# Softmax of two attention layers: exponentials taken on transposed scores in place of transposing the exponentials

## The chip, the cores and the metric

One core of a Trainium2 chip runs the whole kernel. The metric is the device time of one execution in microseconds; the time before is the median of 3 runs.

## The reference

A batch of 64 sequences of 128 tokens with 128 features (`x`), and a context of 77 tokens per sequence, go through four layers of which the change touches the first two. Layer 0 has one attention head over all 128 features, with the context as keys, then a tiny MLP with 4 hidden units, and an attention of the result over itself; layer 1 is a linear attention:

```python
scores = einsum('bqd,bkd->bqk', q, k) * D ** -0.5
probs = softmax(scores, axis=-1)
out = einsum('bqk,bkd->bqd', probs, v)
```

Softmax 0 has the normed `x` as queries (128) and the normed context as keys (77). Softmax 1 has the same tensor, the normed output of the MLP, as queries and keys (128 x 128), so that its matrix of scores is symmetric before the maximum of a row is subtracted. Layers 2 and 3 are larger: four attentions of 16 heads, a mixture of 8 experts with 512 hidden units each, and a feed-forward network.

## The kernel before, in words

Four sequences make a group, so there are 16 groups. The kernel is a pipeline of passes: a pass works on up to five groups at once, each in another stage. Two passes fill the pipeline: in them stage `n` (layers 0 and 1 of one group) runs, but no experts. The next 14 passes have both: one written out before the loop, 13 in a hardware loop (`Fori`). The last 3 passes, behind the loop, have no stage `n`. Within a pass each engine has one queue of instructions in a fixed order. That order is written by hand in `TURNS`, a string per engine whose letters say which of four lists comes next: `h` the heavy one (experts `in{e}_{half}`, `out{e}_{half}`, then the 16-head attentions `score`, `max`, `turned`, `weigh`, `copy`, `back`), `x` the projections, norms and sums, `l` the layers 0 and 1, `i` the inputs. A generator per list yields the name of a phase and then issues its instructions. A name without a `yield` in the generator of an engine leaves its place in that engine's order empty. All waits between engines are semaphores, and `at()` works out the count that a wait needs.

The order in which the phases around the change stand in the loop:

- TensorE: `scores0`, `kv_a`, `out0_1`, (`max0`), `kv_b`, `in2_0`, `scores0_t`, `n31_turn`, `in2_1`, `out1_0`, `values0`, `out1_1`, `hidden0`, `in3_0`, ... `in4_0`, `scores1`, `in4_1`, (`max1`), `proj3`, `scores1_t`, `query3`, `out3_0`, `values1`, `out3_1`, `in5_0`, ... `linear`, ... `out7_1`, `score1_0`, `score1_1`. The names in brackets are empty places before.
- ScalarE: `in1_1`, `x_turn`, `kv_a`, `max0`, `kv_b`, `in2_0`, (`scores0_t`), `in2_1`, `values0`, ... `in4_0`, `max1`, (`scores1_t`), `in4_1`, `in5_0`, `proj3`, `x1_turn`.
- VectorE: `scores0`, `scores0_t`, `values0`, ... `scores1`, `out1_1`, `scores1_t`, `values1`, `x1_turn`, `x1_elu`, `linear`, `l1_norm`, ... `score1_0`.

An expert half `in{e}_{half}` is two groups of three f16 matmuls of 512 columns on TensorE (L1219 to L1221), each followed by one gelu on ScalarE (L745). TensorE may write the bank of hidden chunk k only when gelu k - 1 is done. `out{e}_{half}` is 8 f32 matmuls of 128 columns (L1230). On VectorE every expert is added to `x_s3` (L965).

Softmax 0 goes as follows. TensorE writes the scores of four sequences into the PSUM bank `Z` (called `turned_bank` in the profile, as `O` is `weighed_bank`), queries on partitions. VectorE reduces the maximum with its sign changed (L868) and scales it into `shift0` (L871). ScalarE takes four exponentials, one per sequence, each with its column of `shift0` as bias (L686). TensorE turns the four results (four transposes, keys on partitions), VectorE copies them from PSUM to `p0` (L874), and TensorE weighs the values with them (L1175). The sum of a softmax comes from a column of ones in the values. Softmax 1 is the same with `max1` (L894), `shift1` (L896), `e1` (L703), four transposes, `p1` (L899) and L1200. All transposes stand under L1132, the line of the helper `turn`; those of the softmaxes are the ones that read `e`. Exponentials and gelus need different tables in ScalarE: a switch is an ACT_TABLE_LOAD, which the compiler puts ahead of the first activation of the other kind.

In the two fill passes TensorE has nothing else to do while the layers run.

Of the kernel before, what the change touches and what calls it, by code (L numbers as in the profile page):

```python
# [11 lines left out]
ACT = mybir.ActivationFunctionType  # L12
ALU = mybir.AluOpType
AX = mybir.AxisListType

P = 128
D = 128
T = 128
C = 77
GROUP = 4  # L20
# [139 lines left out]
def alone(stream):  # L160
# [20 lines left out]
    s0=1, max0=1, shift0=1, e0=1, p0_t=1, p0=1, hpre=1, h_steps=2, h_in=1, h=1, h_t=1, h_t_sb=1,  # L181
    cross=1, cross_g=1, s1=1, max1=1, shift1=1, e1=1, p1_t=1, p1=1, l1_pv=1, pv1_steps=3, x1=1,
# [10 lines left out]
def build(nc, a, out, steps):  # L193
    with ExitStack() as ctx:
        def sb(name, shape, dt=F32):
            return ctx.enter_context(nc.sbuf_tensor(name, shape, dt))

        S = {n: ctx.enter_context(nc.semaphore(n)) for n in PER}
# [39 lines left out]
        def at(g, name, count=None):  # L238

            count = PER[name] if count is None else count  # L240
            count += g.lead * PER[name] + START.get(name, 0)
            return g.values.get(PER[name] * g.stride, count) if g.values else g.step * PER[name] + count
# [39 lines left out]
        O, Z, X = psum[0], psum[1], psum[2:4]  # L282
# [5 lines left out]
        fc1_b = sb("fc1_b", [P, 4])  # L288
        fc2_aug = sb("fc2_aug", [5, D])
# [7 lines left out]
        expert_id = sb("expert_id", [P, EXPERTS])  # L297
        ident = sb("ident", [P, P])
# [33 lines left out]
        class Moments:  # L332
            def __init__(self, s):
# [16 lines left out]
        l_hat, l_feat = sb("l_hat", [P, GROUP, D]), sb("l_feat", [P, N])  # L350
# [8 lines left out]
        p0 = sb("p0", [C, N])  # L359
        h_t = sb("h_t", [5, N])  # L360
        p1 = sb("p1", [P, N])
        x1_phi = sb("x1_phi", [P, N])
        l1_sum = p1[:].rearrange("p (b d) -> p b d", b=GROUP)
        norm1_f = sb("norm1_f", [P, GROUP * C])
# [5 lines left out]
        max0 = sb("max0", [P, GROUP])  # L370
        shift0 = sb("shift0", [P, GROUP])
        e0 = sb("e0", [P, GROUP, C])
        h_rden = sb("h_rden", [P, GROUP])
        h_mul = sb("h_mul", [P, GROUP, 4])
        h_in = sb("h_in", [P, GROUP, 4])
        h = sb("h", [P, GROUP, 5])
        cross_g = sb("cross_g", [P, GROUP, D])
        cross_hat = sb("cross_hat", [P, GROUP, D + 1])
        max1 = sb("max1", [P, GROUP])
        shift1 = sb("shift1", [P, GROUP])  # L380
        e1 = sb("e1", [P, GROUP, T])
        pv1_rden = sb("pv1_rden", [P, GROUP])
        skip = sb("skip", [P, GROUP, D])
        x1 = sb("x1", [P, GROUP, D])
# [23 lines left out]
                 (fc1_b[:], a["fc1_b"]), (fc2_aug[:], a["fc2_aug"])]  # L408
# [15 lines left out]
        def seq_keys(b, nk):  # L424
            return slice(b * nk, (b + 1) * nk)

        def seq_tok(b):
            return slice(b * T, (b + 1) * T)
# [223 lines left out]
        def _(act):  # L652
# [10 lines left out]
            def layers(g):  # L663
# [20 lines left out]
                act.wait_ge(S["shift0"], at(g, "shift0"))  # L684
                for b in range(GROUP):
                    last = act.activation(e0[:, b, :], Z[:, seq_keys(b, C)], ACT.Exp, bias=shift0[:, b:b + 1],  # L686
                                          scale=D ** -0.5)
                last.then_inc(S["e0"], 1)
                yield "kv_b"
                act.wait_ge(S["kv"], at(g, "kv", 2))  # L690
                act.activation(kv[:, 3, :], O[:, 0:D + 1], ACT.Copy).then_inc(S["kv_sb"], 1)
                yield "values0"
# [8 lines left out]
                act.wait_ge(S["shift1"], at(g, "shift1"))  # L701
                for b in range(GROUP):
                    last = act.activation(e1[:, b, :], Z[:, seq_tok(b)], ACT.Exp, bias=shift1[:, b:b + 1],  # L703
                                          scale=D ** -0.5)
                last.then_inc(S["e1"], 1)
# [121 lines left out]
        def _(dve):  # L827
# [36 lines left out]
            def layers(g):  # L864
# [5 lines left out]
                dve.wait_ge(S["max0"], at(g, "max0"))  # L870
                dve.tensor_scalar(shift0[:], max0[:], D ** -0.5, None, ALU.mult).then_inc(S["shift0"], 1)  # L871
                yield "scores0_t"
                dve.wait_ge(S["p0_t"], at(g, "p0_t"))
                dve.tensor_copy(p0[:], Z[0:C, :]).then_inc(S["p0"], 1)  # L874
# [12 lines left out]
                cross = by_seq(O)  # L887
# [7 lines left out]
                dve.wait_ge(S["max1"], at(g, "max1"))  # L895
                dve.tensor_scalar(shift1[:], max1[:], D ** -0.5, None, ALU.mult).then_inc(S["shift1"], 1)  # L896
                yield "scores1_t"
                dve.wait_ge(S["p1_t"], at(g, "p1_t"))
                dve.tensor_copy(p1[:], Z[:]).then_inc(S["p1"], 1)  # L899
# [229 lines left out]
        def _(pe):  # L1129
            def turn(dst, src, n=P, width=P):  # L1130
                for b in range(GROUP):
                    last = pe.transpose(dst[0:width, b * n:(b + 1) * n], src(b), ident[0:n, 0:n])  # L1132
                return last

            def layers(r):
                g = r.n
# [27 lines left out]
                last.then_inc(S["kv"], 1)  # L1164
                yield "kv_b"
# [3 lines left out]
                pe.wait_ge(S["e0"], at(g, "e0"))  # L1169
                turn(Z, lambda b: e0[:, b, :], P, C).then_inc(S["p0_t"], 1)  # L1170
# [21 lines left out]
                last.then_inc(S["s1"], 1)  # L1192
                yield "scores1_t"
                pe.wait_ge(S["e1"], at(g, "e1"))
                turn(Z, lambda b: e1[:, b, :]).then_inc(S["p1_t"], 1)
                yield "values1"
                pe.wait_ge(S["cross_g"], at(g, "cross_g"))
# [300 lines left out]
def laid_out(inputs):  # L1498
# [18 lines left out]
    f32 = np.float32  # L1517
# [29 lines left out]
    def repeat(v):  # L1547
        return np.broadcast_to(v, (P, *v.shape))
# [15 lines left out]
        "expert_id": repeat(np.arange(EXPERTS, dtype=f32)),  # L1564
    }
# [15 lines left out]
```

## Time and profile before

| | |
|---|---|
| median of 3 runs | 2895.61 us (2889.97 to 2904.61) |
| profiled execution, own time | 2895.61 us |
| its span | 2893.7 us, 72843 instructions |
| mean granted clock of TensorE | 0.925 |
| TensorE matmuls | busy 2450.4 us (85%), 28224 records |
| TensorE weight loads | 1706.0 us (59%) |
| VectorE | 1572.3 us (54%), 4577 instructions |
| ScalarE | 1590.1 us (55%), 2443 instructions |
| GpSimd | 558.9 us (19%) |
| DMA | mean 29 GB/s |

Busy shares are averages over passes of some 164 us, in which the first 60 us (experts and layers 0 and 1) and the rest (attentions) have different limits. The records of matmuls overlap: each is shown until its result is written, so the distance from one start to the next, the pitch, tells what a matmul costs in a row of them, and the mean duration does not.

### The profile page before, as it was taken

To read this page: it belongs to the slowest core of one execution; us is meant where nothing else is said; L and a number is where in the kernel's file an instruction comes from. 1 tells how busy PE (TensorE), PEld (TensorE's weight loads), DVE (VectorE), ACT (ScalarE), POOL (GpSimd) and SP (SyncE) were. 2 spreads that over 40 slices of the span, in tenths; PEclk is the share of its full clock that TensorE was granted. 3 is DMA by queue.
4 is the path that set the end of the run, shared out by engine and by line. 5 is a ranking of instruction groups with operands and counts; after the bars stand their busy time and mean duration, and the time that the engine had idled before them with its cause. 6 is when DMAs were issued, how large, how long until landed. Compare 5 with 4: busy or idle time off the path is not lost. (4 is left out here: it accounts for less than half of the span.)

```text
span 2893.7 us, 72843 instructions
## 1 busy us (share of the span) xinstructions
PE 2450.4 (85%) x28224; PEld 1706.0 (59%) x28224; DVE 1572.3 (54%) x4577; ACT 1590.1 (55%) x2443; POOL 558.9 (19%) x726
## 2 busy tenths in 40 slices
PE   3647889898989889898989989898988989898975
PEld 2434656575756656575656657575665657564643
DVE  3253546656474656656474655647375665635232
ACT  1325555656666665656665655656556565644442
POOL 3111112221222222221122222121122222121111
PEclk9568889999999999999999999998999999997976
DMA  2100011101010111111020110101011110110000
GB/s 110 33 16 19 16 34 28 33 19 32 23 43 23 28 35 32 28 23 32 23 43 23 28 33 23 32 21 41 23 30 36 28 33 19 32 28 17 17 20 16
DMA packets 103791, 84.85 MB, mean 29 GB/s; under 512 B 15000, under 2 KB 102681, under 8 KB 102937
## 3 DMA queue, kind: packets, MB, share of 16 engines
q1 hardware_dynamic: 103449, 79.91, 11.8%
q8 instruction: 261, 4.28, 0.6%
q14 instruction: 81, 0.66, 0.1%
HBM read 14.21 MB, written 4.19 MB: 6 GB/s over the span
## 5 line engine op out<-in xcount | busy, mean ns | idle before, releaser
L977 DVE TENSOR_REDUCE smax<-by_query_banks 128x8 f32<-128x616 f32 (+1 forms) x512 | 516.1, 1008 | 304.9 <-PE by_query_banks L1293 302.5
L763 ACT ACTIVATE probs<-by_key_banks 77x1024 f32<-77x1024 f32 (+1 forms) x512 | 518.7, 1013 | 216.1 <-PE by_key_banks L1315 213.9
L1230 PEld LDWEIGHTS by_key_banks<-moe_w,hid 128*128 128x128 f32 x4096 | 478.2, 192 | 21.0 <-issue 7.2
L1230 PE MATMUL by_key_banks<-moe_w,hid 128*128 128x128 f32 x4096 | 483.4, 275 | 0.0
L745 ACT ACTIVATE hid<-by_query_banks,cols 128x512 f32<-128x512 f32 x512 | 337.5, 687 | 260.4 <-PE by_query_banks L1221 258.9
L1363 PE MATMUL weighed_bank<-probs,values 128*32 128x128 f32 x8192 | 356.3, 296 | 3.1 <-ACT probs L763 2.2
L1293 PE MATMUL by_query_banks<-k_int,q_int 32*128 32x128 f16 (+1 forms) x4096 | 197.4, 219 | 143.4 <-DVE smax L977 100.8
L1293 PEld LDWEIGHTS by_query_banks<-k_int,q_int 32*128 32x128 f16 x4096 | 117.6, 98 | 311.8 <-issue 203.5
L1363 PEld LDWEIGHTS weighed_bank<-probs,values 128*32 128x32 f32 x8192 | 206.8, 115 | 92.6 <-issue 40.7
L1219 PE MATMUL by_query_banks<-moe_hi,moe_w_hi 128*128 128x512 f16 x512 | 199.6, 390 | 60.9 <-issue 45.1
L1315 PE MATMUL by_key_banks<-q_int,k_int 32*128 32x128 f16 x4096 | 218.1, 229 | 6.3 <-ACT probs L763 6.0
L529 POOL TENSOR_TENSOR light_var_eps<-light_mean_var,ln_eps 128x4 f32<-128x4 f32 x96 | 26.9, 280 | 994.8 <-DVE light_mean_var L834 994.8
L758 ACT ACTIVATE m_sb<-turned_bank 16x128 f16<-16x128 f32 x256 | 68.0, 266 | 263.6 <-PE turned_bank L1345 262.0
L1220 PE MATMUL by_query_banks<-moe_lo,moe_w_hi 128*128 128x512 f16 x512 | 199.4, 389 | 0.0
L1221 PE MATMUL by_query_banks<-moe_hi,moe_w_lo 128*128 128x512 f16 x512 | 199.1, 389 | 0.0
L1376 PE MATMUL turned_bank<-ident,o_sb 128*128 128x128 f32 x1024 | 172.5, 293 | 8.0 <-DVE o_norm L986 8.0
L965 DVE SCALAR_TENSOR_TENSOR x_s<-by_key_banks,gates,x_s 128x128 f32<-128x128 f32 x512 | 143.5, 342 | 48.2 <-PE by_key_banks L1230 46.6
L768 ACT ACTIVATE o_sb<-weighed_bank 128x512 f32<-128x512 f32 x256 | 151.1, 590 | 8.1 <-PE weighed_bank L1363 7.8
L655 ACT ACTIVATE feat<-light_bank,cols 128x512 f32<-128x512 f32 x80 | 62.2, 777 | 168.7 <-PE light_bank L1132 166.8
L1315 PEld LDWEIGHTS by_key_banks<-q_int,k_int 32*128 32x128 f16 x4096 | 124.0, 97 | 50.8 <-issue 43.9
L1376 PEld LDWEIGHTS turned_bank<-ident,o_sb 128*128 128x128 f32 x1024 | 113.8, 145 | 64.2 <-issue 59.3
L529 POOL TENSOR_TENSOR layers_var_eps<-layers_mean_var,ln_eps 128x4 f32<-128x4 f32 x32 | 6.5, 202 | 719.2 <-DVE layers_mean_var L834 719.2
(232 smaller groups left out, 3897.9 us busy)
## 6 DMA issues: line engine op xcount, KB each, us to landing
q_int<-q_nat SPq DMA_DIRECT2D x256, 128.0 KB, 2.7
k_int<-k_nat SPq DMA_DIRECT2D x128, 128.0 KB, 2.7
k_int<-k_nat SPq DMA_DIRECT2D x128, 77.0 KB, 2.3
x_tok<-in_x SPq DMA_DIRECT2D x17, 256.0 KB, 3.0
q_int<-m_sb SPq DMA_DIRECT2D x256, 4.0 KB
out<-res SPq DMA_DIRECT2D x16, 256.0 KB, 2.3
ctx_tok<-in_ctx SPq DMA_DIRECT2D x17, 154.0 KB
hid<-in_moe_w SPq DMA_DIRECT2D x1, 2048.0 KB
```

What stands on the lines that cost most here:

```text
L745: act.activation(hidden[e % 2][:, c, :], A[c % 2], ACT.Gelu, bias=col(f"moe_b1_{e}_{c}")).then_inc(S["gelu"], 1)
L763: act.activation(probs[h % 2][0:nk], by_key[0:nk], ACT.Exp, scale=DH ** -0.5)\
L768: act.activation(o_sb[h % 2][:], O[:], ACT.Copy).then_inc(S["o_sb"], 1)
L977: dve.tensor_reduce(smax[h // 2 % 2][:, pair, :], scores, AX.X, ALU.max, negate=True)\
L1219: pe.matmul(A[c % 2], moe_w1[0][:, e, c, :], moe_hi[:], start=True, stop=False)
L1220: pe.matmul(A[c % 2], moe_w1[0][:, e, c, :], moe_lo[:], start=False, stop=False)
L1221: pe.matmul(A[c % 2], moe_w1[1][:, e, c, :], moe_hi[:], start=False, stop=True)\
L1230: last = pe.matmul(B[e % 2][:, seq_tok(b)], hidden[e % 2][:, c, seq_tok(b)], moe_w2[:, e, c, :], start=(c == 0), stop=(c == CHUNKS - 1))
L1293: done = pe.matmul(A[k][:, seq_keys(b, nk)], x.q_int[rows_of(i), j, seq_tok(b)], x.k_int[rows_of(i), j, seq_keys(b, nk)], start=not CAUSAL ...
L1315: done = pe.matmul(B[k][:, seq_tok(b)], x.k_wide[rows_of(i), at_keys:at_keys + T], x.q_int[rows_of(i), j, seq_tok(b)], start=not CAUSAL[m] ...
L1363: last = pe.matmul(O[VW * b:VW * b + VW, i * T:(i + 1) * T], x.v_wide[:, b, at_head:at_head + VW], probs[h % 2][:, k, seq_tok(b)], start=T ...
L1376: last = pe.transpose(Z[:, i * T:(i + 1) * T], o_sb[h % 2][:, i * T:(i + 1) * T], ident[:])
```

## The change

The exponentials are not turned any more. The maximum is turned instead, a 128 x 4 tile: `max0` (128 queries by 4 sequences, negative) is turned by one transpose into `Z[0:4]` and copied by ScalarE to `max0_t` (4 x 128). Then TensorE computes the scores a second time with keys on partitions (the two operands change roles), and adds to each of them the maximum of its query by a second matmul into the same bank: `pick_seq[:, b, :]` is a 4 x 128 matrix with ones in row b, so that its product with `max0_t` repeats row b of it on all key partitions. ScalarE takes one exponential over all four sequences, with no bias, from PSUM straight to `p0`. Softmax 1 is changed in the same way, with `max1` turned into the bank `O` (hence the wait on `cross_g`, moved up from `values1`). VectorE loses both scalings and both copies. `pick_seq` is one more small load at the start. The argument `dynamic_dma_scratch_size=4096` is dropped. `TURNS` is not changed: the new phases `max0`, `max1` on TensorE and `scores0_t`, `scores1_t` on ScalarE fill places that were empty.

The diff, without the tile declarations and the counts in `PER`:

```diff
@@ act, layers
                 yield "max0"
-                act.wait_ge(S["shift0"], at(g, "shift0"))
-                for b in range(GROUP):
-                    last = act.activation(e0[:, b, :], Z[:, seq_keys(b, C)], ACT.Exp, bias=shift0[:, b:b + 1],
-                                          scale=D ** -0.5)
-                last.then_inc(S["e0"], 1)
+                act.wait_ge(S["max0_t"], at(g, "max0_t"))
+                act.activation(max0_t[:], Z[0:GROUP, 0:P], ACT.Copy).then_inc(S["max0_sb"], 1)
                 yield "kv_b"
...
+                yield "scores0_t"
+                act.wait_ge(S["s0_t"], at(g, "s0_t"))
+                act.activation(p0[:], Z[0:C, :], ACT.Exp, scale=D ** -0.5).then_inc(S["p0"], 1)
...
                 yield "max1"
-                act.wait_ge(S["shift1"], at(g, "shift1"))
-                for b in range(GROUP):
-                    last = act.activation(e1[:, b, :], Z[:, seq_tok(b)], ACT.Exp, bias=shift1[:, b:b + 1],
-                                          scale=D ** -0.5)
-                last.then_inc(S["e1"], 1)
+                act.wait_ge(S["max1_t"], at(g, "max1_t"))
+                act.activation(max1_t[:], O[0:GROUP, 0:P], ACT.Copy).then_inc(S["max1_sb"], 1)
+                yield "scores1_t"
+                act.wait_ge(S["s1_t"], at(g, "s1_t"))
+                act.activation(p1[:], Z[:], ACT.Exp, scale=D ** -0.5).then_inc(S["p1"], 1)
@@ dve, layers
-                dve.wait_ge(S["max0"], at(g, "max0"))
-                dve.tensor_scalar(shift0[:], max0[:], D ** -0.5, None, ALU.mult).then_inc(S["shift0"], 1)
-                yield "scores0_t"
-                dve.wait_ge(S["p0_t"], at(g, "p0_t"))
-                dve.tensor_copy(p0[:], Z[0:C, :]).then_inc(S["p0"], 1)
...
-                dve.wait_ge(S["max1"], at(g, "max1"))
-                dve.tensor_scalar(shift1[:], max1[:], D ** -0.5, None, ALU.mult).then_inc(S["shift1"], 1)
-                yield "scores1_t"
-                dve.wait_ge(S["p1_t"], at(g, "p1_t"))
-                dve.tensor_copy(p1[:], Z[:]).then_inc(S["p1"], 1)
@@ pe, layers
+                yield "max0"
+                pe.wait_ge(S["max0"], at(g, "max0"))
+                pe.transpose(Z[0:GROUP, 0:P], max0[:], ident[:]).then_inc(S["max0_t"], 1)
                 yield "kv_b"
...
                 yield "scores0_t"
-                pe.wait_ge(S["e0"], at(g, "e0"))
-                turn(Z, lambda b: e0[:, b, :], P, C).then_inc(S["p0_t"], 1)
+                pe.wait_ge(S["max0_sb"], at(g, "max0_sb"))
+                for b in range(GROUP):
+                    pe.matmul(Z[0:C, seq_tok(b)], norm1_f[:, seq_keys(b, C)], l_feat[:, seq_tok(b)],
+                              start=True, stop=False)
+                    last = pe.matmul(Z[0:C, seq_tok(b)], pick_seq[:, b, 0:C], max0_t[:], start=False, stop=True)
+                last.then_inc(S["s0_t"], 1)
...
+                yield "max1"
+                pe.wait_ge(S["cross_g"], at(g, "cross_g"))
+                pe.wait_ge(S["max1"], at(g, "max1"))
+                pe.transpose(O[0:GROUP, 0:P], max1[:], ident[:]).then_inc(S["max1_t"], 1)
                 yield "scores1_t"
-                pe.wait_ge(S["e1"], at(g, "e1"))
-                turn(Z, lambda b: e1[:, b, :]).then_inc(S["p1_t"], 1)
+                pe.wait_ge(S["max1_sb"], at(g, "max1_sb"))
+                for b in range(GROUP):
+                    pe.matmul(Z[:, seq_tok(b)], l_feat[:, seq_tok(b)], l_feat[:, seq_tok(b)], start=True, stop=False)
+                    last = pe.matmul(Z[:, seq_tok(b)], pick_seq[:, b, :], max1_t[:], start=False, stop=True)
+                last.then_inc(S["s1_t"], 1)
                 yield "values1"
-                pe.wait_ge(S["cross_g"], at(g, "cross_g"))
                 pe.wait_ge(S["p1"], at(g, "p1"))
@@ laid_out
+        "pick_seq": np.repeat(np.eye(GROUP, dtype=f32)[:, :, None], T, 2),
@@ kernel
-    nc = bacc.Bacc("TRN2", target_bir_lowering=False, num_devices=1, dynamic_dma_scratch_size=4096)
+    nc = bacc.Bacc("TRN2", target_bir_lowering=False, num_devices=1)
```

## Rows read from the trace of the kernel before

**Rows 1.** busy times by stretch: us, PE, PEld, DVE, ACT, POOL, TensorE's clock, DMA share

```profile
128.00:160.00 32.00, 18.02 (x76) 14.29 (x76) 8.57 (x34) 8.74 (x20) 4.06 (x5) 0.53 0.16 38
...
1260.00:1290.00 30.00, 29.47 (x216) 23.84 (x215) 19.36 (x69) 18.37 (x28) 6.04 (x7) 1.00 0.01 1
```

**Rows 2.** timeline of TensorE at softmax 0 of a steady pass (columns: start us, us)

```profile
1244.12 1.95 PE L1230 MATMUL by_key_banks<-moe_w,hid 128*128 128x128 f32 x16
...
1245.90 0.39 PE L1167 MATMUL weighed_bank<-ctx_tok,ctx_phi 77*128 77x129 f32 x2
...
1246.13 0.38 PE L1219 MATMUL by_query_banks<-moe_hi,moe_w_hi 128*128 128x512 f16 x1
...
1247.42 0.60 PE L1132 MATMUL turned_bank<-ident,e 128*77 128x128 f32 x4
...
1247.86 0.60 PE L1132 MATMUL light_bank<-ident,hat 128*128 128x128 f32 x4
...
1249.32 0.39 PE L1219 MATMUL by_query_banks<-moe_hi,moe_w_hi 128*128 128x512 f16 x1 [0.86 <-ACT hid L745]
```

**Rows 3.** timeline of ScalarE in the same stretch

```profile
1247.29 1.28 ACT L745 ACT_TABLE_LOAD   x1
...
1248.58 1.27 ACT L745 ACTIVATE hid<-by_query_banks,cols 128x512 f32<-128x512 f32 x2
```

**Rows 4.** timeline of TensorE at softmax 1 of that pass

```profile
1266.80 0.68 PE L1402 MATMUL light_bank<-ctx_kept,mats 128*128 128x308 f32 x2
...
1268.01 0.66 PE L1132 MATMUL turned_bank<-ident,e 128*128 128x128 f32 x4 [0.53 <-ACT e L703]
...
1268.50 1.02 PE L1404 MATMUL light_bank<-feat,mats 128*128 128x512 f32 x2
```

**Rows 5.** timelines of VectorE and ScalarE in that stretch

```profile
1265.70 0.69 DVE L894 TENSOR_REDUCE max<-turned_bank 128x4 f32<-128x512 f32 x1 [1.66 <-PE turned_bank L1191]
...
1266.81 1.14 ACT L703 ACTIVATE e<-turned_bank,shift 128x128 f32<-128x128 f32 x4
...
1268.70 0.69 DVE L899 COPY p<-turned_bank 128x512 f32<-128x512 f32 x1 [0.96 <-PE turned_bank L1132]
```

**Rows 6.** waits over the span: us in total, times, longest

```profile
PE turned_bank L1132 <- ACT e L703: 12.3, 16, 2.2
...
PE by_query_banks L1219 <- ACT hid L745: 15.6, 25, 1.3
```

**Rows 7.** timelines at `linear` (VectorE) and at `score1_1` (TensorE)

```profile
1282.81 0.16 DVE L921 TENSOR_SCALAR num_den<-weighed_bank 128x3 f32<-128x3 f32 x1 [0.24 <-PE turned_bank L1208]
...
1301.09 0.32 PE L1293 MATMUL by_query_banks<-k_int,q_int 32*128 32x77 f16 x8 [2.00 <-DVE smax L977]
```

**Rows 8.** timeline of the first fill pass, all engines

```profile
23.18 1.96 PE L1157 MATMUL turned_bank<-norm_f,l_feat 128*128 128x77 f32 x8 [0.96 <-ACT l_feat L655]
...
26.56 0.49 ACT L681 ACTIVATE kv<-weighed_bank 128x387 f32<-128x387 f32 x1 [3.52 <-PE weighed_bank L1163]
...
29.88 1.87 PE L1175 MATMUL weighed_bank<-v,p 77*128 77x5 f32 x8 [0.78 <-DVE p L874]
...
44.96 0.69 DVE L894 TENSOR_REDUCE max<-turned_bank 128x4 f32<-128x512 f32 x1 [2.53 <-PE turned_bank L1191]
...
49.08 1.63 PE L1200 MATMUL weighed_bank<-cross_hat,p 128*128 128x129 f32 x6 [0.88 <-DVE p L899]
```

**Rows 9.** groups by shape: busy us, mean ns, idle before

```profile
L758 ACT ACTIVATE m_sb<-turned_bank 16x128 f16<-16x128 f32 x256 | 68.0, 266 | 263.6 <-PE turned_bank L1345 262.0
...
L661 ACT ACTIVATE ctx_phi<-ctx_phi 77x512 f32<-77x512 f32 x17 | 10.7, 628 | 0.2
```

**Rows 10.** timeline of TensorE at `cross` of the steady pass

```profile
1256.92 1.15 PE L1183 MATMUL weighed_bank<-fc_aug,h_t 5*128 5x128 f32 x8
...
1258.00 0.39 PE L1219 MATMUL by_query_banks<-moe_hi,moe_w_hi 128*128 128x512 f16 x1
```

**Rows 11.** timeline of SyncE's DMA issues at the start

```profile
4.15 0.41 SPq L447 DMA_DIRECT2D fc_aug<-in_fc_aug  x1
```

More of the change, by code:

```diff
@@ L180 @@
     ctx_min=1, ctx_exp=1, ctx_phi=1, v0=1, v0_sb=1, kv=2, kv_sb=2,
-    s0=1, max0=1, shift0=1, e0=1, p0_t=1, p0=1, hpre=1, h_steps=2, h_in=1, h=1, h_t=1, h_t_sb=1,
-    cross=1, cross_g=1, s1=1, max1=1, shift1=1, e1=1, p1_t=1, p1=1, l1_pv=1, pv1_steps=3, x1=1,
+    s0=1, max0=1, max0_t=1, max0_sb=1, s0_t=1, p0=1, hpre=1, h_steps=2, h_in=1, h=1, h_t=1, h_t_sb=1,
+    cross=1, cross_g=1, s1=1, max1=1, max1_t=1, max1_sb=1, s1_t=1, p1=1, l1_pv=1, pv1_steps=3, x1=1,
     x_steps=2, skip=1, turn_x1=1,
@@ L297, in build @@
         expert_id = sb("expert_id", [P, EXPERTS])
+        pick_seq = sb("pick_seq", [GROUP, GROUP, T])
         ident = sb("ident", [P, P])
@@ L370, in build @@
         max0 = sb("max0", [P, GROUP])
-        shift0 = sb("shift0", [P, GROUP])
-        e0 = sb("e0", [P, GROUP, C])
+        max0_t = sb("max0_t", [GROUP, P])
         h_rden = sb("h_rden", [P, GROUP])
@@ L379, in build @@
         max1 = sb("max1", [P, GROUP])
-        shift1 = sb("shift1", [P, GROUP])
-        e1 = sb("e1", [P, GROUP, T])
+        max1_t = sb("max1_t", [GROUP, P])
         pv1_rden = sb("pv1_rden", [P, GROUP])
@@ L407, in build @@
         loads = [(cols[:], a["cols"]), (fc1_w[:], a["fc1_w"]), (rows[:], a["rows"]), (mats[:], a["mats"]),
-                 (fc1_b[:], a["fc1_b"]), (fc2_aug[:], a["fc2_aug"])]
+                 (fc1_b[:], a["fc1_b"]), (fc2_aug[:], a["fc2_aug"]), (pick_seq[:], a["pick_seq"])]
         expert_loads = [(router_w[:], a["router_w"]), (router_b[:], a["router_b"]), (expert_id[:], a["expert_id"]),
```

## The prediction

> **What bounds the kernel now.** I read four views, in this order. First the busy time by stretch (length, then busy time and records of each engine, then the granted clock): in the expert half of a steady pass TensorE is busy 29.47 of 30.00 us at clock 1.00, VectorE 19.36 and ScalarE 18.37; in the second fill pass TensorE is busy 18.02 of 32.00 us at clock 0.53 [rows 1]. So there are two regimes: the two fill passes, where the layer runs alone as one chain at half clock, and 14 passes with experts, where TensorE is the bound and only its own records and its gaps count.
>
> Then the timeline of TensorE around each softmax. A line `pe.matmul` in f32 leaves two records, a transpose leaves one: 16 records of an expert's output go from 1244.12 to 1245.90, 0.111 us each [rows 2], so an f32 matmul of 128 moving columns costs 0.223 us and four transposes 0.44 us (1247.42 to 1247.86) [rows 2]. In the first softmax the reader is to see one hole: after the turn of `hat` (four transposes, done by pitch at 1248.30) the next expert input starts at 1249.32, so 1.02 us are lost by pitch (0.86 on the profile's count, which adds the tail of a matmul). ScalarE causes it: a table load at 1247.29, then `hid` from 1248.58 [rows 3]. In the second softmax `proj3` starts at 1266.80; its two records of 308 columns take 308/128 of 0.111 each, 0.53 us, and the turn of `e1` starts at 1268.01: 0.68 us lost [rows 4], because the exponentials run from 1266.81 to 1267.95 [rows 5]. The waits confirm that it repeats: 12.3 us in 16 times for `e1`; the wait on `hid` is 15.6 us in 25 [rows 6].
>
> Last, what follows. `linear` sends its result to VectorE at 1282.81 (VectorE had idled 0.24 us for it); from there VectorE's chain runs up to the first `smax`, and TensorE waits 2.00 us for that at 1301.09 [rows 7]. The path thus goes TensorE, `linear`, VectorE, `score1_1`. What is added on TensorE ahead of `linear` moves all of it; nothing that the change takes from VectorE lies behind 1282.81.
>
> **The change, steady pass, first softmax.** Removed on TensorE: four transposes, 0.44 us. Added: the turn of `max0`, one record, 0.11, and 8 matmuls, 16 records, 1.78 (the weight of 4 rows is bounded further down). `max0` costs no wait: its reduction is over before the expert output that stands ahead of it in TensorE's order, and its copy (4x128; the nearest row, 16x128, takes 0.266 [rows 9]) has the 0.22 of `kv_b` and the 1.29 of `in2_0` as cover. If that cover were gone it would cost 0.3.
>
> The hole goes. ScalarE now does the copy, `kv_b`, and the `in2_0` gelus with the gelu table still in place: `in2_0` now starts at 1246.24, and its chunks of three matmuls (0.215 each, tail 0.38) end at 1247.1 and 1247.7, so the gelus (0.64 each [rows 3]) end by 1248.4. `in2_1` needs just these and is reached at 1249.8. Behind them come the exp table load (1.28), one exponential over 77x512 (0.628 [rows 9]) once the scores end at 1249.5, and the gelu load: `p0` is ready at 1250.4, the `in2_1` gelus at 1253.0. TensorE asks for `p0` at 1252.9 (after `in2_1` 1.29 and `out1_0` 1.78) and for those gelus in `in3_0`, past 1255. So the new wait has 2.5 us of cover. Sum: 0.11 + 1.78 - 0.44 - 1.02 = +0.43 us.
>
> The Trainium skill ("ScalarE: Activation LUTs", What ACT_TABLE_LOAD costs) adds a drain of about 1.38 us to each load. The row has 1.28 for the load and the gelu 0.01 later [rows 3], so the trace does not show it here. By the page `h` would come some 0.3 us late, about +4 us in 14 passes.
>
> **Second softmax.** Removed: four transposes, with an exposed weight load 0.49 (1268.01 to 1268.50 [rows 4]), and the 0.68 wait. Added: the turn of `max1` 0.11 (its reduction ends at 1266.39, `in4_1` at 1266.80 [rows 4, 5]: no wait; were `in4_1` gone it would wait some 0.8), and 16 records, 1.78. The copy runs 1267.1 to 1267.4 beside `proj3`, which now ends at 1267.44: the wait is just met, but the first weight load can no longer run ahead of it. The nearest row is `cross`, also behind a wait on ScalarE: its eight records take 1.08 (1256.92 to 1258.00 [rows 10]) where the pitch gives 0.89. I take these 0.19, and 0 as the lower bound. Sum: 0.11 + 1.78 + 0.19 - 0.49 - 0.68 = +0.91 us. The new scores end at 1269.6 with their tail, `p1` is ready at 1270.3 and wanted after `query3` (two records of 512 columns, 0.89) and `out3_0` (1.78), at 1272.1. The `in4_1` gelus, which ran from 1269.3 before, now queue behind the exponential and the gelu load and end at 1272.8; `in5_0` wants them at 1274.7, 1.9 us later. VectorE loses its two tiny scalings and two copies of 0.69 [rows 5]; it was waiting before them and after them, so this is worth nothing. ScalarE's small exponentials take 1.14 for `e1` [rows 5] and 0.63 after: off the path.
>
> Steady: 1.34 us x 14 = 18.8 us. Bounds: below, no load in the open, 1.15 x 14 = 16. Above, the 1.08 for eight records is not an open load but the price of a short operand (`cross` has 5 rows, `pick_seq` 4 [rows 10]): then the eight `pick_seq` records of each softmax cost 0.19 more, the open load stays too, and the copy shows by 0.1: 1.82 x 14 = 25.5.
>
> **Fill passes.** At half clock a record is 0.223 (eight take 1.96 with their tail [rows 8]). First softmax: `kv` is copied from 26.56 to 27.05, so `kv_b` runs 27.11 to 27.56, then 16 records 3.57 and a tail of 0.2 to 31.3, exponential 0.63, values at 32.05 where they stood at 29.88 [rows 8]: +2.2. Second: the maximum ends at 45.65; turn 0.45, copy 0.27, three hand-overs of 0.05, 16 records 3.57 with first load and tail 0.4, exponential 0.63: 51.2 where 49.08 stood [rows 8]: +2.1. The chain is bare, so all counts: 4.3 x 2 = +8.6 us. Nothing above it beyond 0.5 each (10.6); below, at full clock, 1.8 less each: 1.4.
>
> **The rest.** One more load of 8 KB ahead of the first instruction: an issue takes 0.41 [rows 11]; I take 0.5, between 0 and 2. The scratch size touches no transfer, as all issues are SyncE's: 0. Two semaphore waits more or less per pass lie behind running matmuls: 0.
>
> **Sum**: 18.8 + 8.6 + 0.5 = +27.9 us. The profiled execution took 2895.61 us (span 2893.7, 1.9 around it) and is itself the median of three: 2895.6 + 27.9 = 2923.5, +0.96%. The runs spread from 2889.97 to 2904.61; I put what a measurement can tell at 0.5%, 14.5 us.
>
> **The rivals.**
> *Clock (slower, but less).* The fill chain stood at half clock while TensorE idled much of it [rows 1]; four runs of 16 records, in place of short turns, might bring it to the full one. Then the four runs cost 1.8 less each: +20.7, 2916. For it: TensorE is busier there than it was. Against it: the eight records of the first fill layer and the clock of the second stand at half, and the chain keeps its waits between the runs [rows 1, 8]. Chance 0.12. The Trainium skill ("TensorE: Matmul & The Clock Gate", Part 4: PE-mode transpose) says that transposes do not count as busy for the clock, which points this way; rows cannot part it, as short matmuls and turns alternate in them.
> *Cover fails (slower, more).* If the `in4_1` gelus come over 1.9 us later than I have them, or the `in2_1` ones over 2.5 us, TensorE waits in `in5_0` or `in3_0`. One more microsecond per pass gives +42, 2937. Chance 0.08: no row has ScalarE that late.
> *Absorbed (same).* If the wait of 2.00 us at `score1_1` did not move with `linear`, the 1.34 would vanish in it: +9, 2905. Against it: VectorE waits for `linear` [rows 7]; though by only 0.24. Chance 0.10.
> *VectorE's relief (faster).* The place is VectorE's queue up to `score1_1`. If it never waited for TensorE from 1268 on, the two copies and two scalings (0.69 x 2, and twice the 0.16 of the tiny scaling in rows 7, with gaps 1.9 us) [rows 5, 7] would shorten the 2.00 us wait, and the added matmuls would lie in it: -1.9 x 14 = -27, 2869. It decides where VectorE has under 0 idle before `linear`; it has 0.24 there and 0.96 before the copy it loses [rows 5, 7]. Chance 0.07.
> *The change does not do what it says* (the turn left in place) cannot be: the instructions are other ones.
>
> **How the numbers follow.** Forecast 0.63, the others as above. Its own range is 16 + 1.4 = 17 to 25.5 + 10.6 + 2 = 38, so 2913 to 2934, and 5 us either way for the scatter of a median: 2908 to 2939. The range that leaves out two in ten takes in the clock case and the upper half of the cover case and reaches to the absorbed one: 2904 to 2941. Slower by over 0.5% holds the forecast, clock and cover (0.83, less 0.03 for scatter): 0.80; same: 0.13; faster: 0.07.
>
> **What the profile after would show.** Right: `e1`'s wait and most of `hid`'s at `in2_1` gone; the 19.8 us from the expert output ahead of `kv_b` (its end, 1245.90) to the second maximum (1265.70) grown by 0.4; `query3` 0.9 later behind `scores1`; records of f32 matmuls 512 more in number (8 code lines' worth twice, 32 records x 16), at the pitch of 0.111; the 2.00 us wait unchanged; the values in the fill passes 2.2 and 2.1 later. Wrong: an idle before the new scores or before `in5_0`, a record pitch over 0.13, a first `smax` that comes no later than before, or another clock in the fill passes.

## The result and the profile after

The changed kernel takes 2972.76 us (median of 4 runs, 2969.05 to 2976.30), the kernel before beside it 2892.79. The ratio is 1.0289, with a 95% interval of 1.0259 to 1.0320: 80 us slower, where 28 were forecast. The direction is right and the size is three times the forecast, outside its range.

The page of the profile says: span 2971.0 us (2893.7 before), PE 2549.8 us in 28640 records, which is the 416 more that the change adds (512 of matmuls, 32 turns of maxima, 128 turns fewer), granted clock 0.926 (0.925 before). TensorE is busy as before in a steady pass, and the second fill pass is still at half clock, now with more TensorE work in it (the two stretches, as in [rows 1]: length, busy time and records of PE, PEld, DVE, ACT, POOL, clock, DMA share and GB/s):

```profile
128.00:160.00 32.00, 21.66 (x89) 15.19 (x89) 7.00 (x28) 8.32 (x17) 5.99 (x7) 0.55 0.17 40
...
1312.00:1342.00 30.00, 30.00 (x208) 23.68 (x208) 17.36 (x71) 17.55 (x24) 2.44 (x3) 1.00 0.00 1
```

TensorE at softmax 0 of a steady pass, the answer to [rows 2]:

```profile
1298.26 0.27 PE L1156 MATMUL turned_bank<-ident,max 128*4 128x128 f32 x1
1298.37 0.39 PE L1159 MATMUL weighed_bank<-ctx_tok,ctx_phi 77*128 77x129 f32 x2
...
1299.89 0.38 PE L1163 MATMUL turned_bank<-l_feat,norm_f 128*77 128x128 f32 x2
1300.20 0.44 PE L1165 MATMUL turned_bank<-max_t,pick_seq 4*77 4x128 f32 x2
1300.57 0.44 PE L1163 MATMUL turned_bank<-l_feat,norm_f 128*77 128x128 f32 x2
...
1302.80 0.66 PE L1121 MATMUL light_bank<-ident,hat 128*128 128x128 f32 x4
1303.29 0.38 PE L1221 MATMUL by_query_banks<-moe_hi,moe_w_hi 128*128 128x512 f16 x1
```

The hole ahead of `in2_1` is gone: the expert input at 1303.29 follows without a wait. But the 16 new records take from 1299.89 to 1302.80, 2.91 us, where the forecast had 1.78. Each pair is 0.37 us from the next, not 0.22. And at softmax 1, the answer to [rows 4]:

```profile
1320.86 0.68 PE L1404 MATMUL light_bank<-ctx_kept,mats 128*128 128x308 f32 x2
1321.38 0.49 PE L1196 MATMUL turned_bank<-l_feat 128*128 128x128 f32 x2
1321.80 0.48 PE L1197 MATMUL turned_bank<-max_t,pick_seq 4*128 4x128 f32 x2
1322.21 0.49 PE L1196 MATMUL turned_bank<-l_feat 128*128 128x128 f32 x2
...
1324.71 1.12 PE L1406 MATMUL light_bank<-feat,mats 128*128 128x512 f32 x2
```

Here the 16 records take 3.33 us (1321.38 to 1324.71), 0.42 from pair to pair, and no idle time stands in front of any of them. ScalarE beside it, the answer to [rows 3]: the table loads and exponentials lie where TensorE does not ask for them.

```profile
1300.80 1.28 ACT L690 ACT_TABLE_LOAD   x1
1302.90 0.59 ACT L690 ACTIVATE p<-turned_bank 77x512 f32<-77x512 f32 x1 [0.82 <-PE turned_bank L1165]
1303.51 1.28 ACT L744 ACT_TABLE_LOAD   x1
1304.81 1.26 ACT L744 ACTIVATE hid<-by_query_banks,cols 128x512 f32<-128x512 f32 x2
```

VectorE's rows of that pass cut it into stretches: the first maximum, the second, and `linear`'s result, the answers to [rows 5, 7].

```profile
1295.96 0.48 DVE L867 TENSOR_REDUCE max<-turned_bank 128x4 f32<-128x308 f32 x1 [3.86 <-PE turned_bank L1146]
...
1319.66 0.69 DVE L888 TENSOR_REDUCE max<-turned_bank 128x4 f32<-128x512 f32 x1 [1.67 <-PE turned_bank L1187]
...
1339.12 0.16 DVE L910 TENSOR_SCALAR num_den<-weighed_bank 128x3 f32<-128x3 f32 x1 [0.23 <-PE turned_bank L1210]
```

From the first to the second maximum 23.70 us, where the kernel before has 22.10 in every steady pass; from there to `linear` 19.46, where it has 17.11. In the kernel before these two distances repeat to 0.01 us over the 13 passes of the loop, so they measure the change much more sharply than the whole time does; I use them below as "stretch A" (which holds softmax 0) and "stretch B" (which holds softmax 1). Behind them nothing moved: from `linear` to the first `smax` 17.42 (17.41 before), and `score1_1` still waits for it as in [rows 7]:

```profile
1357.37 0.32 PE L1295 MATMUL by_query_banks<-k_int,q_int 32*128 32x77 f16 x8 [1.97 <-DVE smax L966]
```

Where the 77.3 us between the two spans are, summed over all 16 passes from VectorE's rows:

| stretch | forecast | measured |
|---|---|---|
| A, 14 passes with experts | +6.0 (0.43 each) | +21.9 (1.60 each) |
| B, 14 passes with experts | +12.7 (0.91 each) | +44.4 (2.35 each, and 11.5 in six passes) |
| A and B, two fill passes | +8.6 | +15.0 |
| all else | +0.5 | -4.0 |

### The profile page after: what moved, and what is told of

Its sections match the earlier page's. It is cut to its first block and busy times, and to the rows that moved or that the text cites. A ratio compares the mean times of both kernels' runs of the same rounds, so it can differ in the third digit from the quotient of the medians.

```text
span 2971.0 us, 73548 instructions
## 1 busy us (share of the span) xinstructions
PE 2549.8 (86%) x28640; PEld 1768.4 (60%) x28640; DVE 1544.0 (52%) x4513; ACT 1583.4 (53%) x2379; POOL 557.9 (19%) x726
## 3 DMA queue, kind: packets, MB, share of 16 engines
q1 hardware_dynamic: 103457, 79.92, 11.5%
## 5 line engine op out<-in xcount | busy, mean ns | idle before, releaser
L1232 PEld LDWEIGHTS by_key_banks<-moe_w,hid 128*128 128x128 f32 x4096 | 486.8, 195 | 23.0 <-issue 9.2
L1232 PE MATMUL by_key_banks<-moe_w,hid 128*128 128x128 f32 x4096 | 491.5, 278 | 0.0
```

The lines of the kernel that those rows point to most:

```text
L1232: last = pe.matmul(B[e % 2][:, seq_tok(b)], hidden[e % 2][:, c, seq_tok(b)], moe_w2[:, e, c, :], start=(c == 0), stop=(c == CHUNKS - 1))
```

## The experiments

**Is the comparison steady?** The kernel before, run again under another name, with no edit.

> The kernel before, once more, as a measure of scatter. Every theory expects a ratio of 1.000 within 0.4%; the trace shows how much the clock alone moves the two fill passes and a steady pass between two executions of one program (139.1 us for the second fill pass and 162.8 to 167.0 for the steady ones in the trace at hand).

Ratio 0.9992 [0.9974, 1.0010]. Its stretches A and B are 22.10 and 17.11 again. A difference of 0.2% can be told with ten runs.

**Which softmax?** The changed kernel with one of the two put back as it was. For `e3_only0` (and the other way round for `e4_only1`):

```diff
@@ pe, layers
-                for b in range(GROUP):
-                    pe.matmul(Z[:, seq_tok(b)], l_feat[:, seq_tok(b)], l_feat[:, seq_tok(b)], start=True, stop=False)
-                    last = pe.matmul(Z[:, seq_tok(b)], pick_seq[:, b, :], max1_t[:], start=False, stop=True)
+                turn(Z, lambda b: e1[:, b, :]).then_inc(S["p1_t"], 1)
```

> Softmax 0 as in the changed kernel, softmax 1 as in the kernel before. If the steady passes and the fill passes account for all: 1.6 us x 14 and 3.6 x 2 and 0.7 at the start, +30 us, 2923. By the prediction on record it would have been 0.43 x 14 + 2.2 x 2 + 0.5, +11 us, 2904.

> Softmax 1 as in the changed kernel, softmax 0 as in the kernel before. If passes account for all: 2.36 us x 14 and 4.1 x 2 and 0.7, +42 us, 2935. By the prediction on record 0.91 x 14 + 2.1 x 2 + 0.5, +17.5, 2910. If this and softmax 0 alone sum to some 72 and not to the 80 measured for both, 8 us of the result are neither's (the clock behind the fill passes).

Softmax 0 alone: 1.0115 [1.0079, 1.0152]; stretches A 23.70 and B 17.11. Softmax 1 alone: 1.0208 [1.0171, 1.0246]; A 22.10, B 19.46 in all but one pass of the loop. Their sum, 1.15% + 2.08%, is 2.89% within the intervals; each costs in its stretch what it costs in the changed kernel, and neither spills into the other's stretch. Softmax 0 alone came where it was expected (2921.9 and 2923), softmax 1 alone 11 us above (2946.3 and 2935). Its trace shows 3.3 of them, in two passes whose B is longer than the others'; the rest is not traced.

**What makes a record dear?** Four things differ between the new records and those from which the pitch was read: the operand is short (4 rows), two matmuls accumulate in one place, they wait on ScalarE, and short and long operands alternate. First, the same matmuls with 128 rows, 124 of them zeros:

```diff
-        pick_seq = sb("pick_seq", [GROUP, GROUP, T])
+        pick_seq = sb("pick_seq", [P, GROUP, T])
...
-        max0_t = sb("max0_t", [GROUP, P])
+        max0_t = sb("max0_t", [P, P])
```

> The second operand pair (pick_seq and the turned maximum) is padded with zeros from 4 to 128 rows; the result is the same. Three theories for the pitch of the new scores (0.185 us a record with 77 columns and 0.208 with 128, where 0.111 was forecast). Switch: a weight load is not hidden when it follows a matmul whose operands have another number of rows. Short: a matmul of 4 rows is slow in itself. Accumulate: a matmul that adds to the region which the one right before it has written waits for it. Switch and short both expect 0.111 us a record here, 1.8 us for the 16 records of a softmax in place of 2.91 and 3.33, so 2.6 us less per steady pass, 3.5 less per fill pass, and 1 to 2 more at the start for a load of 256 KB in place of 8: about 2931 us, 1.3% over before. Accumulate expects no change from the changed kernel: 2973.

Ratio 1.0106 [1.0069, 1.0142]: the same number of matmuls, the same accumulation, the same waits, and most of the loss is gone. Stretches A 22.48, B 17.93. The 2915.7 us are 15 below what switch and short expected. A steady pass saves 2.75 us, near the 2.6 expected; beyond that the fill passes save 10.8 us together and not 7, and 11.5 us of B that belong to the clock (further down) are gone. What differs is seen where PEld, the weight loads, are shown beside the matmuls. The changed kernel:

```profile
1321.80 0.29 PEld L1197 LDWEIGHTS turned_bank<-max_t,pick_seq 4*128 4x128 f32 x2
1321.80 0.48 PE L1197 MATMUL turned_bank<-max_t,pick_seq 4*128 4x128 f32 x2
1322.21 0.30 PEld L1196 LDWEIGHTS turned_bank<-l_feat 128*128 128x128 f32 x2
1322.21 0.49 PE L1196 MATMUL turned_bank<-l_feat 128*128 128x128 f32 x2
```

And with 128 rows:

```profile
1275.33 0.30 PEld L1197 LDWEIGHTS turned_bank<-max_t,pick_seq 128*128 128x128 f32 x2
1275.44 0.39 PE L1197 MATMUL turned_bank<-max_t,pick_seq 128*128 128x128 f32 x2
1275.56 0.30 PEld L1196 LDWEIGHTS turned_bank<-l_feat 128*128 128x128 f32 x2
1275.67 0.39 PE L1196 MATMUL turned_bank<-l_feat 128*128 128x128 f32 x2
```

With equal rows the load begins 0.11 us ahead of its matmul, beside the record before. With 4 rows behind 128, or 128 behind 4, it begins only with the group of its matmul: the first load of each pair lies in the open.

Then the same eight 4-row records, but in one block behind the eight of the scores:

```diff
                 for b in range(GROUP):
-                    pe.matmul(Z[:, seq_tok(b)], l_feat[:, seq_tok(b)], l_feat[:, seq_tok(b)], start=True, stop=False)
+                    pe.matmul(Z[:, seq_tok(b)], l_feat[:, seq_tok(b)], l_feat[:, seq_tok(b)], start=(b == 0), stop=False, skip_group_check=True)
+                for b in range(GROUP):
...
```

> Order alone: the four score matmuls of a softmax first, then the four of 4 rows, with one start for the bank; the operands are those of the changed kernel. Switch: two changes of height per softmax in place of eight, so 0.15 x 6 and 0.19 x 6 less, 2.0 us per steady pass and 2.8 per fill pass: about 2939. Short: nothing is gained, as the four 4-row matmuls stay: 2973. Accumulate: the two matmuls on one region are now three others apart, so all of the 2.5 us goes: about 2931. In the trace switch wants 0.111 within each group of four and one open load at its head.

Ratio 1.0178 [1.0138, 1.0217], stretches A 22.78, B 18.31. Its softmax 1:

```profile
1291.76 1.16 PE L1197 MATMUL turned_bank<-l_feat 128*128 128x128 f32 x8
1292.85 1.15 PE L1199 MATMUL turned_bank<-max_t,pick_seq 4*128 4x128 f32 x8
1293.93 1.13 PE L1408 MATMUL light_bank<-feat,mats 128*128 128x512 f32 x2
```

Eight 4-row records in a row take 1.08 us: 0.89 by the pitch and one open load of 0.19. So the short operand is not dear by itself, and it is not the accumulation either. The change from one to the other is. The time, 2936.0 us, lies near the 2939 that switch expected.

**One price for each change?** The order turned round for every second sequence (scores, maximum, maximum, scores):

```diff
-                    pe.matmul(Z[:, seq_tok(b)], l_feat[:, seq_tok(b)], l_feat[:, seq_tok(b)], start=True, stop=False)
-                    last = pe.matmul(Z[:, seq_tok(b)], pick_seq[:, b, :], max1_t[:], start=False, stop=True)
+                    pair = [(l_feat[:, seq_tok(b)], l_feat[:, seq_tok(b)]), (pick_seq[:, b, :], max1_t[:])]
+                    for k, (w, x) in enumerate(pair[::-1] if b % 2 else pair):
+                        last = pe.matmul(Z[:, seq_tok(b)], w, x, start=(k == 0), stop=(k == 1))
```

> The changed kernel with the order of the two matmuls turned round for every second sequence: scores, maximum, maximum, scores, scores, maximum, maximum, scores. There are 4 changes between a 128-row and a 4-row operand per softmax where the changed kernel has 7, and the same records. If each change costs one open weight load (0.15 us with 77 columns, 0.19 with 128), softmax 0 gains 3 x 0.15 = 0.45 and softmax 1 gains 3 x 0.19 = 0.57 us, 1.0 x 14 passes = 14 us, with the fill passes about 2 more: 2956 us. If the cost were one of each 4-row matmul, whatever stands beside it: 2973 us.

Ratio 1.0230 [1.0203, 1.0256], 2958.8 us. (The changed kernel has eight changes in a softmax, not seven: the way back, to `hat` or `query3`, is one too. Here the block ends with 128 rows, so there are four.)

```profile
1310.80 0.71 PE L1198 MATMUL turned_bank<-max_t,pick_seq 4*128 4x128 f32 x4
1311.44 0.71 PE L1198 MATMUL turned_bank<-l_feat 128*128 128x128 f32 x4
```

Four records of one kind take 0.64 us: 0.45 by the pitch and 0.19 for the one change. The four kernels together, same records in all, in steady passes:

| kernel | changes in a softmax | A | over 0 changes | B | over 0 changes |
|---|---|---|---|---|---|
| 128 rows | 0 | 22.48 | | 17.93 | |
| grouped | 2 | 22.78 | 0.30 = 2 x 0.15 | 18.31 | 0.38 = 2 x 0.19 |
| order turned round | 4 | 23.10 | 0.62 = 4 x 0.155 | 18.70 | 0.77 = 4 x 0.19 |
| changed kernel | 8 | 23.70 | 1.22 = 8 x 0.15 | 19.46 | 1.53 = 8 x 0.19 |

At full clock the price is one per change. It differs with the columns of the weights, 77 in softmax 0 and 128 in softmax 1, and not with the rows of the short operand, as the next experiment shows. The Trainium skill ("TensorE: Matmul & The Clock Gate", LDWEIGHTS (loading the stationary operand)) has the load's duration by its columns alone; the trace agrees, 0.29 for two loads of 4 rows and 0.30 for two of 128.

**Which row counts are alike?** The operand padded to 100 rows, and to 64:

```diff
-        pick_seq = sb("pick_seq", [GROUP, GROUP, T])
+        pick_seq = sb("pick_seq", [64, GROUP, T])
```

> Padded to 100 rows in place of 128. If it is the group of 32 rows that has to be the same, 100 rows fill the same four groups as 128 and the loads are hidden: as with 128, about 2916, 0.111 us a record. If any difference in rows opens the load, as with 4 rows, about 2972, 0.185 and 0.208.

> The changed kernel with pick_seq, max0_t and max1_t padded with zeros to 64 rows (two groups of 32, where the 4-row operand has one and the scores' 128-row operand has four). If any change in the number of groups of 32 rows between two matmuls puts the weight load in the open, the records stand as in the changed kernel, 16 in 2.9 to 3.3 us, and the time is about 2973 us. If only an operand inside a single group does it, it stands as with 128 rows: 16 records in 1.75 us, 2913 us. In between (the load is hidden in proportion to the rows shared): 2940 us.

100 rows: 1.0057 [1.0039, 1.0075], A 22.50, B 17.93, as with 128. 64 rows: 1.0260 [1.0235, 1.0284], A 23.71, B 19.48, as with 4. Its pairs stand as in the changed kernel:

```profile
1294.11 0.44 PE L1165 MATMUL turned_bank<-max_t,pick_seq 64*77 64x128 f32 x2
1294.47 0.44 PE L1163 MATMUL turned_bank<-l_feat,norm_f 128*77 128x128 f32 x2
```

So there is no loss by halves: 64 rows pay in full, 100 nothing. `kv_b`, with 77 rows, also stands between neighbours of 128 without a loss (1298.37 to 1298.59 for its two records), so in this kernel the border lies between 64 and 77. A change between two short operands, of 4 and of 64 rows say, stands in none of the kernels. The Trainium skill ("TensorE: Matmul & The Clock Gate", The mechanism) says that a weight load overlaps with matmuls in flight "only when row_grp differs", that is, when it goes to another strip of 32 rows; a few lines above, the same section also has a load run ahead when it goes to "the background weight buffer". Here the measurement differs from the first of the two: between operands of the same rows, 128 and 128 or 4 and 4, the load is hidden, and it is open where the rows change from up to 64 to over 64 or back. Why, no run here shows.

**Was the 0.19 of [rows 10] the same thing?** The prediction had read it as the price of a wait. The kernel before, with the 5-row operands of `cross` padded:

```diff
-        fc2_aug = sb("fc2_aug", [5, D])
+        fc2_aug = sb("fc2_aug", [P, D])
...
-        h_t = sb("h_t", [5, N])
+        h_t = sb("h_t", [P, N])
```

> The kernel before with the two 5-row operands of `cross` (fc2_aug and h_t) padded with zeros to 128 rows; nothing else differs. It tests how the prediction read the 1.08 us of those eight records (0.89 by the pitch). If the 0.19 came from the wait on ScalarE ahead of them, as the prediction has it, the records still take 1.08 and the stretch from the first maximum to the second stays at 22.10 us. If it comes from the change from 128-row operands to 5-row ones and back, they take 0.89, the start of the next expert record comes 0.25 to 0.3 us sooner, and the stretch is about 21.83 us; over 16 passes about -4.5 us, 0.15% of the time, at the edge of what the timing can tell, so that the trace decides.

In the kernel before, the copy that the records wait for, and the expert record ahead of them:

```profile
1255.73 0.59 ACT L697 ACTIVATE h_t<-turned_bank 5x512 f32<-5x512 f32 x1 [1.48 <-PE turned_bank L1132]
...
1256.61 0.38 PE L1221 MATMUL by_query_banks<-moe_hi,moe_w_lo 128*128 128x512 f16 x1
```

And with the padding:

```profile
1256.89 0.38 PE L1221 MATMUL by_query_banks<-moe_hi,moe_w_lo 128*128 128x512 f16 x1
1257.10 1.05 PE L1183 MATMUL weighed_bank<-fc_aug,h_t 128*128 128x128 f32 x8
1257.99 0.38 PE L1219 MATMUL by_query_banks<-moe_hi,moe_w_hi 128*128 128x512 f16 x1
```

The eight records take 0.89 and no longer 1.08, with the same wait on ScalarE ahead of them, and stretch A falls from 22.10 to 21.80: the 0.19 was a change of rows, and the way in had cost 0.1 more (0.31 from the expert record to the first of the eight, 0.21 with the padding). The wait cost nothing: the copy had ended at 1256.32, 0.6 us ahead of the records at 1256.92. In the two fill passes A stays as it was, so on the whole time this is 0.30 x 14 = 4.2 us. The ratio of 0.9998 [0.9982, 1.0014] can't tell it; the trace can.

**The added matmuls alone, and no maximum at all.** `e6_no_pick` leaves out the eight matmuls that add the maximum (so the maximum is not subtracted); `e8_direct` leaves the maximum out from the start: the scores are computed once, with keys on partitions, and the exponential reads them with no shift.

```diff
-                    pe.matmul(Z[:, seq_tok(b)], l_feat[:, seq_tok(b)], l_feat[:, seq_tok(b)], start=True, stop=False)
-                    last = pe.matmul(Z[:, seq_tok(b)], pick_seq[:, b, :], max1_t[:], start=False, stop=True)
+                    last = pe.matmul(Z[:, seq_tok(b)], l_feat[:, seq_tok(b)], l_feat[:, seq_tok(b)], start=True, stop=True)
```

> The changed kernel without its 8 matmuls of 4 rows per pass: the maximum is reduced, turned and copied, but not subtracted from the scores. Switch: with them go their records and all open loads, 2.0 + 2.3 us per steady pass and some 7 per fill pass: -75 against the changed kernel, about 2898, and 0.111 us per record in the scores that stay. If their records alone cost (0.111 each, 16 a pass), it is 1.8 per steady pass and the scores stay slow: about 2940.

> No maximum: the scores are computed once, with keys on partitions, and the exponential is taken on them as they are (the softmax is the same as long as no exponential overflows; for these inputs none does). It leaves out of the kernel before the four transposes, both waits and VectorE's four instructions per softmax pair. By the sections of the trace: 0.44 + 1.02 at softmax 0 and 0.49 + 0.68 at softmax 1, 2.6 us per steady pass, and 0.9 + 3.4 per fill pass: -46 us, about 2845, 1.6% faster than before. A theory in which VectorE's chain behind linear sets the pace on its own would leave the steady passes as they are: -9 us.

Without the eight matmuls: 1.0058 [1.0036, 1.0081], 2909.3 us where 2898 was expected. Stretches A and B fall to 21.61 and 17.03. That is 2.09 and 2.43 less than in the changed kernel, as switch wants, and in sum 0.57 less than in the kernel before. But the gain is lost between the last `smax` and the next first maximum: 39.6 us on average over the twelve turns of the loop, where the kernel before has 37.7 and, run again, 37.4. In the kernel before, the turn of `ctx_hat` follows the last record of an expert input at once:

```profile
1395.27 0.63 PE L1221 MATMUL by_query_banks<-moe_hi,moe_w_lo 128*128 128x512 f16 x1
1395.69 0.65 PE L1132 MATMUL weighed_bank<-ident,ctx_hat 77*128 77x77 f32 x4
```

Without the eight matmuls TensorE stands still between the two. The bracket gives the idle time; "issue" means that the profile shows nothing that it waits for:

```profile
1396.37 0.63 PE L1221 MATMUL by_query_banks<-moe_hi,moe_w_lo 128*128 128x512 f16 x1
1398.80 0.77 PE L1121 MATMUL weighed_bank<-ident,ctx_hat 77*128 77x77 f32 x4 [1.79 <-issue]
```

From start to start these are 1.2 to 2.8 us in each of the twelve, 2.1 on average, and 0.2 to 0.4 in the kernel before. That is 1.7 us a pass, most of what is lost. The clock does not make the hole. Around these records the clock stands at its lower level, 1.2 GHz, in both kernels (columns as in [rows 1]):

```profile
1392.80:1396.20 3.40, 3.04 (x11) 1.48 (x12) 0.00 (x0) 0.95 (x2) 0.32 (x1) 0.51 0.61 133
```

and without the matmuls:

```profile
1396.30:1400.30 4.00, 2.21 (x12) 1.51 (x11) 0.00 (x0) 1.11 (x2) 0.00 (x0) 0.50 0.41 88
```

The kernel before has such a fall at this place in 10 of the twelve passes; and the first of the twelve without the matmuls has a hole of 1.94 us and no fall of the clock. What TensorE waits for in the hole stays open.

No maximum: 0.9884 [0.9860, 0.9909], 2859.5 us, faster than both kernels, but 14 us above the 2845 expected. Its runs lie between 2848.3 and 2869.0, and the one that was profiled is the fastest of them, so its trace can't tell where the 14 us are. With `cross` padded as well:

```diff
-        h_t = sb("h_t", [5, N])
+        h_t = sb("h_t", [P, N])
```

> The kernel without any maximum (e8_direct) with the same padding of `cross`: about 4.5 us less than the 2859.5 us of e8_direct by the change of rows, 2855 us; 2859.5 us if the padding does nothing.

Ratio 0.9856 [0.9822, 0.9891], 2851.8 us. The two intervals overlap, so the padding's own part is shown by the trace of `e11_cross128` alone. Without the shift the softmax holds only as long as no exponential overflows, which it doesn't on these inputs; whether that may be relied on is not a question of time.

## Why the prediction missed the size

**The step that failed** is the price of the new matmuls, "16 records, 1.78". It stands in the sum twice for a steady pass and, as 3.57 at half clock, twice for a fill pass. It took the pitch of 0.111 us from 16 records of one kind [rows 2] and gave it to records of two kinds in turn. The one row that showed what a short operand does among long ones [rows 10] was read as "the first weight load can no longer run ahead of it", a cost of the wait, once per softmax. `e11_cross128` shows that the wait costs none of it, and the rows of the kernel before could have said so, as the copy had ended 0.6 us earlier. The forecast did weigh "the price of a short operand" as its upper bound, and there it was near the cause; but it charged 0.19 per block of eight, where the matmuls of a softmax change eight times. With 8 x 0.15 and 8 x 0.19 the forecast would have been 0.43 + 1.2 = +1.6 and 0.91 + 1.5 = +2.4 for a pass, where 1.60 and 2.35 were measured.

**Softmax 0, the other terms.** The turn of the maximum costs 0.11, its copy no wait, the 1.02 us hole is gone, and `p0` and the gelus come in time. With 128 rows, where nothing but the pitch is left, stretch A grows by 0.38; forecast 0.43.

**Softmax 1, the other terms.** The 0.68 us wait is gone, the copy is just in time, and the gelus behind the exponential hold nothing up. With 128 rows stretch B grows by 0.82; forecast 0.91. The open load behind the wait is 0.11 there (1274.67 to 1275.00 for a pair that else takes 0.22), not the 0.19 taken.

**Fill passes.** Forecast +2.2 and +2.1 per pass, measured +3.58 and +3.33 in the two passes, and +4.03 and +4.03. It is the same missed term at half clock. The two records of a matmul take 0.64 here, 0.43 with 128 rows:

```profile
142.06 0.70 PE L1165 MATMUL turned_bank<-max_t,pick_seq 4*77 4x128 f32 x2
...
142.70 0.71 PE L1163 MATMUL turned_bank<-l_feat,norm_f 128*77 128x128 f32 x2
...
146.63 0.59 ACT L690 ACTIVATE p<-turned_bank 77x512 f32<-77x512 f32 x1 [4.60 <-PE turned_bank L1165]
```

8 x 0.21 = 1.7 in softmax 0, and 8 x 0.29 = 2.3 in softmax 1, where the two take 0.72; that brings the forecast to 3.9 and 4.4. In `e2_grouped`, with two changes, the first fill pass grows by 2.3 and 2.25, near the forecast.

**The rivals.** *Clock*: not in the changed kernel; its values in the first fill pass take 1.87 for eight records, as in [rows 8]. But with 128 rows they do come at full clock:

```profile
32.42 1.06 PE L1171 MATMUL weighed_bank<-v,p 77*128 77x5 f32 x8 [0.68 <-ACT p L690]
```

and there the two softmaxes of that pass cost only 0.75 and 1.02. With 100 rows, where the same records stand at the same pitch, they do not:

```profile
34.04 1.87 PE L1171 MATMUL weighed_bank<-v,p 77*128 77x5 f32 x8 [0.68 <-ACT p L690]
```

There softmax 0 costs 2.11 and softmax 1 again 1.02. So the full clock that the rival described does occur in fill passes, but not each time, and what decides it stays open. *Cover fails*, *Absorbed* and *VectorE's relief* did not happen: no wait stands in front of `in3_0` or `in5_0`, the wait at `score1_1` is 1.97 (2.00), and VectorE waits 0.23 for `linear` (0.24).

**What no term had.** In five of the 13 full passes stretch B is 21.11 and not 19.46, and in the third pass, where the kernel before has 16.25, it is 5.56 longer than before. The passes are alike up to `query3`, and then the clock falls for some 3 us, though TensorE has been busy all the time (in each of the five, for at least 5 us ahead of it):

```profile
813.00:821.00 8.00, 8.00 (x42) 5.14 (x40) 2.17 (x10) 4.11 (x6) 0.00 (x0) 1.00 0.00 0
...
820.00:823.00 3.00, 3.00 (x11) 2.12 (x12) 0.00 (x0) 2.55 (x4) 0.00 (x0) 0.66 0.00 0
```

In sum 11.5 us. The kernel before has no such pass (17.11 in every full one), `e4_only1` has one beside its third, `e9_pick64`, with the same open loads, has its third alone, and `e1_pick128` has none. So it is no fixed price of the change, and what decides it stays open. The remaining -4.0 us are not traced; they are within what single passes scatter elsewhere: from the first `smax` to the last they vary between 68.3 and 72.3 us in the kernel before.

## What to carry to other kernels

A pitch read from a run of equal matmuls holds only for a run of equal matmuls: ahead of mixing operands, count the changes between up to 64 and over 64 rows, and price each at one open weight load (in f32 at full clock here 0.15 us with 77 columns, 0.19 with 128; at half clock 0.21 and 0.29). Where a small operand must stand among large ones, pad it with zeros to the large one's rows, or put all the small ones in one block, which leaves two changes. Before a late record is put down to a wait, look when the wait was met: the eight records of `cross` stood behind a wait and behind a change of rows, and the wait had been met 0.6 us earlier. And before a difference is put down to the clock, look whether the other kernel has the same clock at that place.

## What was not expected of the hardware

A matmul of 4 rows costs as much as one of 128, and padding it makes the stream faster: 1.22 and 1.53 us less per softmax, for 124 rows of zeros. The penalty has no middle: 64 rows as 4, 100 as 128. In five of 13 passes, alike up to there, the clock fell although TensorE had been busy in all of the 5 us ahead of it. And taking matmuls out of one place can open a hole in another, on the same engine and with no wait that the profile shows: in `e6_no_pick` 1.7 us per pass, against 0.57 gained.
